# Transposing x3 by DMA instead of TensorE in a four-layer conditional residual stack

## The chip, the cores and the metric

The program runs on one core of one Trainium2 chip. Its time is the device time of one execution in microseconds, compared as the median of several runs. A core has five engines that work side by side, each with its own row of instructions: TensorE (PE, its weight loads shown apart as PEld), VectorE (DVE), ScalarE (ACT), GpSimd (POOL) and SyncE (SP, which here only issues transfers). They meet through semaphores. Transfers run on sixteen DMA engines, fed here from two queues: SP's (q1) and ScalarE's (q10).

## The reference, cut to what matters

64 tokens, each a 64 x 1024 block of float32, go through four residual layers, whose weights depend on indices of the token:

```
x = x + einsum('bct,bcd->bdt', x, W0[id])                 # layer 0: 64x64 matrix of the token
x = x + x @ W1.T + (x @ A1[label]) @ B1.T * 0.5           # layer 1: one matrix and a low-rank term
x = x + x @ W2[id].T                                      # layer 2: one of 16 1024x1024 adapters
x = x + x @ W3.T + 2 * gated low-rank experts(x)          # layer 3: one matrix, top-2 of 8 experts
```

## The kernel before, in words

The tokens are sorted by adapter and taken two at a time: 32 tiles of 128 rows by 1024 columns. Within a tile x1, x2 and x3 are the results of layers 0, 1 and 2, and the output is that of layer 3. Every product with a 1024 x 1024 matrix is made with float16 operands split in a high and a low half (three matmuls for one). So ahead of layers 1, 2 and 3 the rows of x1, x2 or x3 are scaled, split in two float16 halves (`parts`) and transposed (`x1T`, `x2T`, `x3T`), since TensorE contracts over partitions.

The order of the work is written out by hand for each engine. The loop body of TensorE for tile t is: layer 1 of tile t (line 1125 on: projection with A1, 24 products for the first 512 columns, the transposes of x3 of tile t-1, 18 products, the low-rank transpose, 6 products, the low-rank term), then layer 3 of tile t-1 (line 1163 on: the projection that reads x3T first, layer 0 of tile t+1, products, gates), then layer 2 of tile t (line 1253).

A split goes through three engines: VectorE adds and takes the row maximum (`split_scale`), ScalarE writes the high half (`high_part`, L463), VectorE the low half (`split_low`, L742). After that x1 and x2 are transposed by a DMA that ScalarE issues (`transpose_parts`, line 479, DMA at L485), and x3 by sixteen transposes of TensorE into PSUM (`transposes`, L1084) with two copies of ScalarE behind them (`copy_transposed`, L476 and L477). Which of the two is used is told by `on_tensor` (line 269); `parts_before` (line 466) uses it to know what must be done before `parts` is written again.

The adapters of layer 2 are 4 MB of float32 each. SP loads one in four chunks of 1 MB into `raw` (`load_adapter`, DMA at L326); ScalarE bounds it and writes its high part (`high_adapter`, L426), VectorE its low part (`adapter_low`, L675), a chunk at a time. In the loop SP's row for tile t is: x and W0 of tile t+1, a second adapter of tile t if there is one, the first adapter of tile t+1 if it is new, the store of tile t-1. SP has no wait on the splits of x; the chunks wait only until the chunk that was in `raw` has been split. Fourteen adapters are loaded from the loop on (and just ahead of it), so some tiles have a load in them, some have a split, some both and some neither.

`tile_end` (line 585) is ScalarE's part from the high half of x3 to the copy of the low-rank transpose (`copy_lowT`, L490); where the next tile's adapter is new, three chunks of its high part stand in it too.

Of the kernel before, what the change touches and what calls it, by code (L numbers as in the profile page):

```python
# [26 lines left out]
def cond_stack_kernel(nc, x, ids, W0, W1, A1, B1, W2, W3, A3, B3, shape_consts, out):  # L27
# [11 lines left out]
    NT = B * C // P  # L39
# [12 lines left out]
    with ExitStack() as ctx:  # L52
# [6 lines left out]
        def sem(name):  # L59
            return ctx.enter_context(nc.semaphore(name))  # L60
# [149 lines left out]
        xT_done = [sem(f"x{n}T_done") for n in (1, 2, 3)]  # L210
# [21 lines left out]
        def at_adapter(prior, later):  # L232

            return prior + (4 if later else 3)
# [12 lines left out]
        def new_adapter(engine, u, which):  # L247


            flag, r, sl = ((N_1, R_1, SL_1), (N_2, R_2, SL_2))[which]  # L250
            return (engine.value_load(ctl[0:1, flag, bass.ds(u, 1)], min_val=0, max_val=1),  # L251
                    engine.value_load(ctl[0:1, r, bass.ds(u, 1)], min_val=0, max_val=NT),  # L252
                    engine.value_load(ctl[0:1, sl, bass.ds(u, 1)], min_val=0, max_val=1))  # L253
# [4 lines left out]
        def is_last(u):  # L258
            return isinstance(u, int) and u == NT - 1
# [5 lines left out]
        def xT_of(n, u):  # L265

            return xT[0] if n == 2 and is_last(u) else xT[n]

        def on_tensor(n, u):


            return n == 2 or isinstance(u, int) and u == 0

        def unscale_of(n, u):
            column = 3 if n == 2 and is_last(u) else n
# [146 lines left out]
        def _(act):  # L422
            def high_parts(chunks, src, dst, n, scale_ap, done):
                for c in chunks:
                    at, m = c * WCHUNK, min(n, c * WCHUNK + WCHUNK)
                    nc.scalar.activation(dst(at, m), src[:, at:m], ACT.Copy, scale=scale_ap).then_inc(done, 1)  # L426
# [9 lines left out]
            def bound_adapter(prior, later, over, chunks=range(NCHUNK)):  # L436

                i = at_adapter(prior, later)
                for c in chunks:
                    if c == 0:  # L440

                        act.wait_ge(wscale_ready, i)
                    else:

                        act.wait_ge(partmax_ready, i * UNITS + c)
                    bound_chunk(c, raw, WN, raw_chunks(raw_before(prior, later))[c], over, c)

                act.drain()

            def high_adapter(prior, slot, later, chunks):  # L450


                act.wait_ge(wscale_ready, at_adapter(prior, later) + 1)
                high_parts(chunks, raw, lambda c, m: w2[:, bass.ds(slot * (2 * WN) + c, m - c)], WN,
                           wscale[:, bass.ds(slot + SLOT, 1)], whi_ready)

            def high_part(n, u):

                act.wait_ge(scale_ready[n], u + 1)
                if not (isinstance(u, int) and u == 0 and n == 0):  # L460

                    act.wait_ge(*parts_before(n, u))
                nc.scalar.activation(parts[:, HI, :], (x1, x2, x3_of(u))[n], ACT.Copy, scale=scale[:, n:n + 1]  # L463
                                     ).then_inc(hi_ready[n], 1)
# [7 lines left out]
                return (xT_done[before], v + 1) if on_tensor(before, v) else (xT_ready[before], v * 16 + 16)  # L472

            def copy_transposed(n, u):
                act.wait_ge(xT_done[n], u + 1)
                nc.scalar.copy(xT_of(n, u)[:, HI], psT[:, HI])  # L476
                nc.scalar.copy(xT_of(n, u)[:, LO], psT[:, LO]).then_inc(xT_ready[n], 16)  # L477

# [9 lines left out]
            def copy_lowT(u):  # L488
                act.wait_ge(lowT_done, u + 1)
                nc.scalar.copy(lowT[:, :], psU[0:3 * R1, 0:P]).then_inc(lowT_copied, 1)  # L490
# [74 lines left out]
            n, prior, slot = new_adapter(act, 1, 0)  # L565
# [20 lines left out]
            def tile_end(t, n, prior, slot, unbounded):  # L586

                with act.If(n > 0):

                    act.wait_ge(l3_done, t)  # L590
                    bound_adapter(prior, True, over_x3T, unbounded)

                high_part(2, t)
                with act.If(n > 0):
                    high_adapter(prior, slot, True, [0, 1, 2])
                copy_transposed(2, t)
                copy_lowT(t + 1)

            n, prior, slot = new_adapter(act, 2, 0)
# [460 lines left out]
        def _(pe):  # L1060
# [15 lines left out]
            def transposes(n, u):  # L1076
                pe.wait_ge(hi_ready[n], u + 1)
                pe.wait_ge(lo_ready[n], u + 1)
                if n:

                    pe.wait_ge(*((xT_ready[n - 1], 16) if isinstance(u, int) and u == 0 else (xT_ready[2], u * 16)))
                for part in (HI, LO):
                    for k in range(K):
                        last = nc.tensor.transpose(psT[:, part, k, :], parts[:, part, k * P:k * P + P], identh[:, :])  # L1084
                last.then_inc(xT_done[n], 1)

            def projection(xt, w, n, done):

                for k in range(K):
                    for i, (xp, wp) in enumerate(PASSES):  # L1090
                        last = nc.tensor.matmul(psS[:, 0:n], xt[:, xp, k, :], w[:, wp, k * n:k * n + n],  # L1091
                                                start=(k == 0 and i == 0), stop=(k == K - 1 and i == 2))
                last.then_inc(done, 1)

            def product(xt, w, n, blocks):

                for k in blocks:
                    for i, (xp, wp) in enumerate(PASSES):
                        nc.tensor.matmul(psY[:, n * BANK:n * BANK + BANK], xt[:, xp, k, :],  # L1099
                                         w[:, wp, k * D + n * BANK:k * D + n * BANK + BANK],  # L1100
                                         start=(k == 0 and i == 0), stop=False)
# [16 lines left out]
            def low_transpose(t):  # L1118
                pe.wait_ge(low_ready, t + 1)
                nc.tensor.transpose(psU[0:3 * R1, 0:P], lowp[:, :, :].rearrange("p a r -> p (a r)").bitcast(F32), ident  # L1120
                                    ).then_inc(lowT_done, 1)
# [6 lines left out]
            def layer1(t, tiles_before):  # L1128
                pe.wait_ge(xT_ready[0], t * 16 + 16)
                if tiles_before == 2:  # L1130

                    pe.wait_ge(hg_ready, t - 1)
                projection(xT[0], a1, N1, la1_done)
                if tiles_before == 2:

                    pe.wait_ge(out_ready, t - 1)
                product(xT[0], w1, 0, range(K))
                transposes(2, t - 1)
                product(xT[0], w1, 1, BEFORE)
                if tiles_before == 2:  # L1140

                    pe.wait_ge(hgT_copied, t - 1)
                low_transpose(t)
                product(xT[0], w1, 1, AFTER)
                low_rank1(t)
# [233 lines left out]
```

## Time and profile before

| | |
|---|---|
| median of 3 runs | 1465.32 us (1461.06 to 1467.15) |
| span of the profiled execution, from the first to the last instruction | 1461.8 us |
| TensorE busy | 1294.2 us, 89% of the span |
| VectorE, ScalarE busy | 791.4 us (54%), 493.0 us (34%) |
| DMA transpositions | 31 of x1, 31 of x2, median 4.5 and 4.3 us from issue to landing |
| adapter and weight chunks into `raw` | 68 of 1024 KB, median 6.7 us from issue to landing |
| moved by q1 and q10 | 112.36 MB and 32.51 MB |

The time of the profiled execution outside the profile is not recorded apart; its span is 3.5 us below the median of the runs. Busy shares are averages over the span. The start, up to about 200 us, is filled with the preparation of weights; from there to about 1387 us the tiles follow each other.

### The profile page before, as it was taken

Reading aid. Unit: us, or ns where it says so; the run is one execution under the profiler, and the core shown is the slowest. Engines: PE = TensorE matmul, PEld = TensorE weight load, DVE = VectorE, ACT = ScalarE, POOL = GpSimd, SP = SyncE. Lnnn points to the kernel's source line nnn. Section 1 sums busy time; section 2 is a strip of 40 time slices with the busy share of each in tenths; the row PEclk is TensorE's granted clock in tenths of the full one; section 3 lists DMA queues with packets and bytes.
Section 4 is the critical chain, followed back from the end, with each engine's and each line's share of the span. In section 5 each row is a group of like instructions: output and inputs, shape, how many; then the busy total and the mean of one; then the engine's idle time right before and its main releaser. Section 6 shows DMA issues by size and latency. Waiting matters only on the chain.

```text
span 1461.8 us, 25450 instructions
## 1 busy us (share of the span) xinstructions
PE 1294.2 (89%) x7476; PEld 675.6 (46%) x7477; DVE 791.4 (54%) x1716; ACT 493.0 (34%) x542; POOL 13.2 (1%) x46
## 2 busy tenths in 40 slices
PE   1355498999999999999999989999999999989977
PEld 0223254554554454554555445454555445545534
DVE  1663645545744755545654665555744765557452
ACT  1544415114313324114213441514213441543331
POOL 0000000000000000000000000000000000000000
PEclk8577799999999999999999999999999999999989
DMA  8055342243225152253226425244226325452501
GB/s 306 16 111 110 84 147 44 58 147 84 58 58 167 23 170 44 58 173 58 58 60 171 138 50 173 44 137 95 58 58 173 129 49 173 93 134 58 158 15 30
DMA packets 155754, 145.21 MB, mean 99 GB/s; under 512 B 137712, under 2 KB 137840, under 8 KB 146512
## 3 DMA queue, kind: packets, MB, share of 16 engines
q1 hardware_dynamic: 26768, 112.36, 24.9%
q10 hardware_dynamic: 128960, 32.51, 13.2%
q8 instruction: 14, 0.23, 0.1%
q14 instruction: 12, 0.10, 0.0%
HBM read 95.57 MB, written 16.78 MB: 77 GB/s over the span
## 4 chain that ended last, share of the span: by engine, by line
issue 84%; PE 7%; POOLq 6%; DMA 1%; DVE 1%; ACT 0%; POOL 0%; DVEq 0%; ACTq 0%
PE psY L1099 4%; PE psZ L1202 2%; POOLq L397 1%; POOLq L252 1%; POOLq L253 1%; POOLq L251 1%; POOLq L256 1%; PE psS L1091 1%; DMA x1T<-parts 1%; POOL wall L398 0%; PE psY L1113 0%; PE psT L1084 0%; DMA x2T<-parts 0%; POOLq L414 0%; ACT x1T L433 0%
## 5 line engine op out<-in xcount | busy, mean ns | idle before, releaser
L1099 PE MATMUL psY<-w,x1T 128*128 128x512 f16 x1584 | 365.6, 386 | 0.0
L1099 PE MATMUL psY<-w,x3T 128*128 128x512 f16 x1488 | 331.3, 379 | 1.8 <-DVE xs L757 1.8
L1202 PE MATMUL psZ<-w,x2T 128*128 128x512 f16 x1200 | 266.3, 382 | 1.7 <-DMA x2T<-parts 1.7
L463 ACT ACTIVATE parts<-xs,scale 128x1024 f16<-128x1024 f32 x96 | 110.3, 1148 | 383.3 <-DVE scale L713 383.2
L1099 PEld LDWEIGHTS psY<-w,x1T 128*128 128x128 f16 x1584 | 155.9, 100 | 174.5 <-issue 12.7
L1099 PEld LDWEIGHTS psY<-w,x3T 128*128 128x128 f16 x1488 | 145.5, 98 | 180.7 <-issue 14.2
L1202 PEld LDWEIGHTS psZ<-w,x2T 128*128 128x128 f16 x1200 | 116.2, 99 | 146.5 <-issue 12.5
L770 DVE SCALAR_TENSOR_TENSOR xs<-psZ,unscale,xs 128x1024 f32<-128x1024 f32 x32 | 41.1, 1284 | 255.4 <-PE psZ L1202 161.2
L426 ACT ACTIVATE w<-raw,wscale 128x2048 f32 (+1 forms) x68 | 132.6, 1994 | 105.6 <-DVE wscale L664 82.9
L742 DVE SCALAR_TENSOR_TENSOR parts<-xs,scale,parts 128x1024 f16<-128x1024 f32 x96 | 123.1, 1282 | 78.3 <-ACT parts L463 78.3
L675 DVE SCALAR_TENSOR_TENSOR w<-raw,wscale,w 128x2048 f32 (+1 forms) x68 | 157.0, 2349 | 15.1 <-issue 14.5
L708 DVE TENSOR_REDUCE rowmax<-xs 128x1 f32<-128x1024 f32 x96 | 117.1, 1220 | 2.8
L1091 PE MATMUL psS<-a,x1T 128*128 128x160 f16 (+1 forms) x792 | 66.5, 246 | 47.4 <-DMA x1T<-parts 37.7
L757 DVE SCALAR_TENSOR_TENSOR xs<-psY,unscale,xs 128x1024 f32<-128x1024 f32 x32 | 41.0, 1282 | 107.8 <-PE psY L1113 107.5
L1084 PE MATMUL psT<-identh,parts 128*128 128x128 f16 x544 | 40.1, 233 | 66.9 <-DVE parts L742 54.5
L1091 PEld LDWEIGHTS psS<-a,x1T 128*128 128x128 f16 x792 | 60.4, 104 | 60.1 <-issue 36.8
L1208 PE MATMUL psZ<-w,x2T 128*64 128x512 f16 x576 | 66.0, 391 | 18.1 <-issue 18.1
L1084 PEld LDWEIGHTS psT<-identh,parts 128*128 128x128 f16 x544 | 35.4, 105 | 80.7 <-issue 76.9
L636 DVE TENSOR_SCALAR wflip<-wall 128x1 int32<-128x1 int32 x20 | 3.1, 154 | 125.1 <-POOL wall L398 125.1
L1073 PE MATMUL psZ<-xs,w 128*128 128x512 f32 x128 | 63.6, 620 | 5.8 <-DMA w<-in_W 5.8
L433 ACT ACTIVATE x3T<-raw 128x2048 bf16<-128x2048 f32 x28 | 53.5, 1910 | 43.9 <-issue 43.5
L494 ACT CAST hgT<-psU 128x256 fp32r<-128x256 f32 x32 | 11.9, 372 | 149.0 <-PE psU L1160 147.0
(136 smaller groups left out, 904.9 us busy)
## 6 DMA issues: line engine op xcount, KB each, us to landing
raw<-in_W SPq DMA_DIRECT2D x68, 1024.0 KB, 6.7
xs<-in_x SPq DMA_DIRECT2D x64, 256.0 KB, 3.6
out<-xs SPq DMA_DIRECT2D x64, 256.0 KB, 3.2
w<-in_W SPq DMA_DIRECT2D x4, 1024.0 KB, 7.3
w<-in_W SPq DMA_DIRECT2D x64, 16.0 KB, 2.4
xs<-in_A SPq DMA_DIRECT2D x1, 640.0 KB, 4.6
xs<-in_A SPq DMA_DIRECT2D x1, 544.0 KB, 5.4
x3T<-in_B SPq DMA_DIRECT2D x1, 512.0 KB, 14.1
```

What stands on the lines that cost most here:

```text
L426: nc.scalar.activation(dst(at, m), src[:, at:m], ACT.Copy, scale=scale_ap).then_inc(done, 1)
L433: nc.scalar.activation(over[:, 0:m - at], src[:, at:m], ACT.Abs, accum_out=partmax[:, column:column + 1]).then_inc(partmax_ready, adds)
L463: nc.scalar.activation(parts[:, HI, :], (x1, x2, x3_of(u))[n], ACT.Copy, scale=scale[:, n:n + 1]).then_inc(hi_ready[n], 1)
L675: nc.vector.scalar_tensor_tensor(out=lo(c, m), in0=src[:, c:m], scalar=scale_ap, in1=hi(c, m), op0=ALU.mult, op1=ALU.subtract).then_inc(lo ...
L708: nc.vector.tensor_reduce(rowmax[:, n:n + 1], src, X, ALU.max, apply_absolute_value=True).then_inc(scale_chain[n], 1)
L742: nc.vector.scalar_tensor_tensor(out=parts[:, LO, :], in0=src, scalar=scale[:, n:n + 1], in1=parts[:, HI, :], op0=ALU.mult, op1=ALU.subtra ...
L1073: last = nc.tensor.matmul(psZ[:, cols], w0[:, :], xin[:, cols], start=True, stop=True)
L1084: last = nc.tensor.transpose(psT[:, part, k, :], parts[:, part, k * P:k * P + P], identh[:, :])
L1091: last = nc.tensor.matmul(psS[:, 0:n], xt[:, xp, k, :], w[:, wp, k * n:k * n + n], start=(k == 0 and i == 0), stop=(k == K - 1 and i == 2))
L1099: nc.tensor.matmul(psY[:, n * BANK:n * BANK + BANK], xt[:, xp, k, :], w[:, wp, k * D + n * BANK:k * D + n * BANK + BANK], start=(k == 0 an ...
L1202: last = nc.tensor.matmul(psZ[:, cols], xT[1][:, xp, k, :], weights2(v, wp, k, n), start=start, stop=stop)
L1208: last = nc.tensor.matmul(psZ[rows, cols], xT[1][:, xp, k, rows], weights2(slot, wp, k, n), start=start, stop=stop)
```

## The change

`on_tensor` tells now that x3 of the first and of the last tile alone is transposed by TensorE; for the thirty tiles between, `transpose_parts` issues a DMA from ScalarE's queue. The transposes go from TensorE's layer 1 (but for the first time), the two copies go from ScalarE, and in `tile_end` the DMA stands between the first and the second of the three chunks of the adapter's high part. The next writer of `parts` waits for the DMA to land instead of the transposes.

```
@@ on_tensor
-            return n == 2 or isinstance(u, int) and u == 0
+            return isinstance(u, int) and (u == 0 or n == 2 and u == NT - 1)
@@ copy_transposed
-                act.wait_ge(xT_done[n], u + 1)
+                act.wait_ge(xT_done[n], 2 if is_last(u) else u + 1)
@@ tile_end
                 high_part(2, t)
                 with act.If(n > 0):
-                    high_adapter(prior, slot, True, [0, 1, 2])
-                copy_transposed(2, t)
+                    high_adapter(prior, slot, True, [0])
+                transpose_parts(2, t)
+                with act.If(n > 0):
+                    high_adapter(prior, slot, True, [1, 2])
                 copy_lowT(t + 1)
@@ layer1
                 product(xT[0], w1, 0, range(K))
-                transposes(2, t - 1)
+                if tiles_before == 1:
+                    transposes(2, 0)
                 product(xT[0], w1, 1, BEFORE)
```

TensorE's row in the loop, from the projection of layer 1 to that of layer 3 (x1T with A1, then x3T with A3; psT is the PSUM of the transposes, lowp and lowT the low-rank term). Before:

```order
L1091 MATMUL psS<-a,x1T 128x160 x24
L1099 MATMUL psY<-w,x1T 128x512 x24
L1081 REGISTER_ALU
L1084 MATMUL psT<-identh,parts 128x128 x16
L1099 MATMUL psY<-w,x1T 128x512 x18
L1119 REGISTER_ALU
L1120 MATMUL psU<-consts,lowp 96x128
L1099 MATMUL psY<-w,x1T 128x512 x6
L1113 MATMUL psY<-b,lowT 128x512 x2
L1148 REGISTER_ALU
L1091 MATMUL psS<-a,x3T 128x136 x24
```

The transposes stand between 24 and 18 products. The same row of TensorE after, with the line numbers of the changed kernel:

```order
L1093 MATMUL psS<-a,x1T 128x160 x24
L1101 MATMUL psY<-w,x1T 128x512 x42
L1121 REGISTER_ALU
L1122 MATMUL psU<-consts,lowp 96x128
L1101 MATMUL psY<-w,x1T 128x512 x6
L1115 MATMUL psY<-b,lowT 128x512 x2
L1151 ISA
L1093 MATMUL psS<-a,x3T 128x136 x24
```

They are gone and the 42 products stand together; the reader of x3T keeps its place. ScalarE's row in `tile_end`, from the first chunk of the adapter's high part (w from raw, skipped where no adapter is new) to lowT. Before:

```order
L426 ACTIVATE w<-raw,wscale 128x2048
L426 ISA
L426 ACTIVATE w<-raw,wscale 128x2048
L426 ISA
L426 ACTIVATE w<-raw,wscale 128x2048
L594 UNCONDITIONAL_BRANCH
L476 COPY x3T<-psT 128x1024
L477 COPY x3T<-psT 128x1024
L490 CAST lowT<-psU 96x128
```

The copies stand behind all three chunks. The same row of ScalarE after, where `waited` is the small copy ahead of the DMA:

```order
L426 ACTIVATE w<-raw,wscale 128x2048
L594 UNCONDITIONAL_BRANCH
L483 COPY waited<-onecol 128x1
L485 DMA_TRANSPOSE x3T<-parts 128x16x128
L597 COMPARE_AND_BRANCH
L453 REGISTER_ALU
L426 ISA
L426 REGISTER_ALU
L426 ACTIVATE w<-raw,wscale 128x2048
L426 ISA
L426 ACTIVATE w<-raw,wscale 128x2048
L597 UNCONDITIONAL_BRANCH
```

The DMA has moved ahead of the second and third chunk, and the copies are gone; lowT follows behind the last branch.

## Rows read from the trace of the kernel before

**Rows 1.** Stretches of the span: busy time (instructions) of each engine, clock, DMA share.

```profile
core 0: us, PE busy (x) PEld busy (x) DVE busy (x) ACT busy (x) POOL busy (x), PEclk, DMA share, GB/s
200.00:1387.00 1187.00, 1141.92 (x6637) 596.69 (x6635) 662.94 (x1451) 395.74 (x452) 7.79 (x26) 0.99 0.39 98
```

**Rows 2.** Timeline of a plain tile: start, duration, engine, line, operation, [idle before <-releaser].

```profile
599.88 1.83 PE L1091 MATMUL psS<-a,x1T 128*128 128x160 f16 x24
...
604.37 1.28 DVE L742 SCALAR_TENSOR_TENSOR parts<-xs,scale,parts 128x1024 f16<-128x1024 f32 x1 [0.89 <-ACT parts L463]
...
606.73 1.06 PE L1084 MATMUL psT<-identh,parts 128*128 128x128 f16 x16
...
607.62 4.05 PE L1099 MATMUL psY<-w,x1T 128*128 128x512 f16 x18
...
613.38 1.59 PE L1091 MATMUL psS<-a,x3T 128*128 128x136 f16 x24
```

**Rows 3.** Timeline of a tile that splits an adapter.

```profile
565.75 5.79 ACT L426 ACTIVATE w<-raw,wscale 128x2048 f32 x3 [4.60 <-DVE wscale L664]
...
567.26 1.06 PE L1084 MATMUL psT<-identh,parts 128*128 128x128 f16 x16 [3.24 <-DVE parts L742]
...
568.65 6.88 DVE L675 SCALAR_TENSOR_TENSOR w<-raw,wscale,w 128x2048 f32 x3 [0.46 <-issue]
...
573.24 0.26 ACT L490 CAST lowT<-psU 96x128 fp32r<-96x128 f32 x1
...
575.45 1.28 DVE L757 SCALAR_TENSOR_TENSOR xs<-psY,unscale,xs 128x1024 f32<-128x1024 f32 x1
```

**Rows 4.** Timeline of ScalarE: what followed two transpositions of x1.

```profile
794.46 1.91 ACT L433 ACTIVATE x3T<-raw 128x2048 bf16<-128x2048 f32 x1 [1.86 <-issue]
350.46 1.91 ACT L433 ACTIVATE x3T<-raw 128x2048 bf16<-128x2048 f32 x1 [4.44 <-issue]
```

**Rows 5.** The DMA transpositions' line, L485: landing after issue.

```profile
DMA to landing us min/median/max: 4.2/4.4/26.8
```

**Rows 6.** Timeline of three tiles with an adapter load: loads, low half, x3T's reader.

```profile
191.07 2.29 SPq L326 DMA_DIRECT2D raw<-in_W  x4
195.04 1.28 DVE L742 SCALAR_TENSOR_TENSOR parts<-xs,scale,parts 128x1024 f16<-128x1024 f32 x1 [0.81 <-ACT parts L463]
204.24 1.59 PE L1091 MATMUL psS<-a,x3T 128*128 128x136 f16 x24
...
522.14 1.28 DVE L742 SCALAR_TENSOR_TENSOR parts<-xs,scale,parts 128x1024 f16<-128x1024 f32 x1 [0.90 <-ACT parts L463]
525.32 2.30 SPq L326 DMA_DIRECT2D raw<-in_W  x4
531.06 1.60 PE L1091 MATMUL psS<-a,x3T 128*128 128x136 f16 x24
...
643.50 1.28 DVE L742 SCALAR_TENSOR_TENSOR parts<-xs,scale,parts 128x1024 f16<-128x1024 f32 x1 [0.90 <-ACT parts L463]
644.53 2.28 SPq L326 DMA_DIRECT2D raw<-in_W  x4
652.42 1.60 PE L1091 MATMUL psS<-a,x3T 128*128 128x136 f16 x24
```

**Rows 7.** The transposition of x1 among loads at the start; two stretches.

```profile
93.45 6.69 SPq L336 DMA_DIRECT2D raw<-in_W  x4
96.68 1.47 ACTq L485 DMA_TRANSPOSE x1T<-parts  x1
123.55 2.71 PE L1091 MATMUL psS<-a,x1T 128*128 128x160 f16 x19 [18.33 <-DMA x1T<-parts]
...
110.00:115.00 5.00, 0.00 (x0) 0.00 (x0) 0.00 (x0) 0.00 (x0) 0.00 (x0) 0.50 1.01 97
644.50:657.00 12.50, 12.50 (x85) 7.04 (x84) 4.42 (x12) 3.34 (x4) 0.00 (x0) 1.00 0.83 336
```

**Rows 8.** A transposition beside a store, TensorE's restart, and the clock behind it.

```profile
670.77 3.70 ACTq L485 DMA_TRANSPOSE x1T<-parts  x1
680.30 2.41 PE L1091 MATMUL psS<-a,x1T 128*128 128x160 f16 x24 [2.17 <-DMA x1T<-parts]
681.30:684.80 3.50, 3.50 (x19) 2.11 (x17) 0.34 (x3) 1.15 (x1) 0.00 (x0) 0.51 0.00 0
```

## The prediction

> **What bounds the kernel now.** I read the stretches first. Through the loop TensorE is busy 1141.92 of 1187 us at a granted clock of 0.99 [rows 1], so a tile costs what TensorE has to do plus the little it waits; whatever leaves or enters its row counts in full. Then the timeline of one plain tile [rows 2]: the low-rank projection starts at 599.88, sixteen transposes of x3 stand at 606.73, the products go on at 607.62, and the first reader of x3T, the projection of layer 3, starts at 613.38, without a wait. Third, a tile in which a new adapter is split [rows 3]: there TensorE waits 3.24 us for the low half, and the transposed bias row (lowT) comes only at 573.24, because ScalarE has first three weight parts (5.79 us) and two copies in its row. Last, the queue's own timeline, for what moves while x3T would move [rows 6].
>
> **What the change removes.** For 30 of the 32 tiles the sixteen transposes go: 607.62 - 606.73 = 0.89 us of TensorE each [rows 2]. The two copies out of PSUM go from ScalarE; in a plain tile they hid under the products.
>
> **What it adds in a plain tile.** One DMA transposition, issued by ScalarE when the low half is done (604.37 + 1.28 = 605.65), after a copy of one column and a drain, for which I allow 0.3 us. The sixty-two such DMAs of the kernel before land after 4.4 us in the middle [rows 5]: 605.95 + 4.4 = 610.4. The reader would now want x3T at 613.38 - 0.89 = 612.5. So 2.1 us of slack, and the products of layer 1 hide it. Gain 0.89 us in each of the five plain tiles: -4.5 us. Without that cover it would cost the landing, 4.4 us, per tile.
>
> **What it adds in a tile that splits an adapter** (14 of them, one per load of the loop). The row of ScalarE becomes: first part, DMA, parts two and three, lowT. The first part ends at 565.75 + 5.79/3 = 567.68. Issuing a transposition holds ScalarE itself: the next instruction started 1.86 us later in the clean case and 4.44 us later where the queue was busy [rows 4]. With 0.2 us for the small copy, parts two and three start at 569.8 and end at 573.6; lowT then, against 573.24: 0.4 us late. VectorE's low parts feel it more: part two can start at 571.7, and two of 2.29 us end at 576.3, where the three ended at 568.65 + 6.88 = 575.53; behind them stands the addition that makes x2 (575.45), for which TensorE's products of layer 3 wait. Late by 0.8 us. Bounds: a gain of 0.89 if neither is last, a loss of 3.0 with the busy queue. No transfer of SP is in flight there, so I take 0.8: 14 x 0.8 = +11 us.
>
> **What it adds where an adapter is being loaded.** This is the term that decides. The chunks of the next adapter (four of 1 MB) are issued by SP early in a tile. Of the 14 loads in the loop three go chunk by chunk, late in the tile. The other eleven go at once, and each meets the new DMA. Five are like the load at 644.53: the low half ends at 643.50 + 1.28 = 644.78, the transposition would be issued at 645.1, and SP issues its four from 644.53 on in 2.28 us, so the transposition falls between the second and the third. Five are like the load at 525.32: the low half ends at 523.42, the transposition goes out at 523.7, 1.6 us ahead of the load. One, at 191.07, is 5.2 us ahead of its tile's low half (196.32) [rows 6].
>
> What a transposition costs inside such a load, the trace of before shows once. At 96.68 x1T is issued among four chunks that SP issues from 93.45 on, and TensorE starts on x1T at 123.55: 26.87 us. Alone the queue moves 336 GB/s for the 12.5 us of a load; in the shared stretch it moves 97 [rows 7]. So the two do not add up, they slow each other. The bounds of one landing are thus 4.2 us (the cleanest) and 26.87. The one row with a transposition among such chunks is the long one, and I take it where the order is the same:
> - Five tiles: 645.1 + 26.87 = 672.0 against the 652.42 at which the reader now starts: 19.5 us each, +98 us.
> - Five tiles with a head start of 1.6 us: that is 36% of a clean 4.4 us; I let the other 64% take 64% of 26.87, 17.1 us. It lands at 525.3 + 17.1 = 542.4, against 531.06: 11.4 us each, +57 us. Bounds: none lost (523.7 + 4.4 is before 531.06) and 19.5.
> - The one at 191.07: all four chunks are ahead, done 12.5 us later at 203.6; then at most 4.4: 208 against 204.24, with part of the 4.4 under the load: +3 us.
>
> A long wait also costs clock. After a wait of 2.17 us for x1T TensorE restarts at 680.30 and is granted 0.51 for 3.5 us (the 1.2 GHz level) [rows 8], so half of 3.4 us is lost: 1.7. Behind such a restart stand 14 us of layer 3's products with nothing to hide it: ten tiles, +17 us.
>
> **The sum.** -4.5 + 11 + 98 + 57 + 3 + 17 = +181.5 us on a span of 1461.8: 1643.3. The median of the runs shown is 1465.3, 3.5 us above the span for what lies around it. So 1647 us.
>
> **A page against the row.** The Trainium skill, "DMA: Bandwidth & Descriptors", section "Queues, rings and completion order", says that each DMA engine goes round-robin over the queues that have work, one packet at a time. By this a transposition beside a load would get its turn at every packet and take about twice its clean time; the row at 123.55 shows six times. By the rule the sum is that of rival A, by the row it is mine.
>
> **Rivals.**
> - A, fair sharing. For it: x1T issued at 670.77, beside the store of a tile and the loads of x, is read at 680.30, 9.53 us later [rows 8], so sharing need not cost 27 us. Against it: a store and the loads of x are 0.5 MB each, and here 4 MB are in the way. Then the five tiles read at 645.1 + 9.5 = 654.6, 2.2 late, the other five at 533.2, 2.1 late: 22 us; with 17 of clock, 11, 3 and -4.5 it is +48: 1514 us.
> - B, the other side: TensorE's time is all that counts, and the change is faster. The mechanism is the plain tile's, in all 30: 30 x 0.89 = 27 us off, 1438. It decides at one point: in the tile at 644.53 x3T must land within 6.4 us (from 645.1 to 651.5, the earlier time of the reader), and ScalarE's hold at the issue must not reach lowT. For it: the clean landing of 4.4. Against it: the 9.53 us of [rows 8] with a fraction of the traffic, and the hold of 1.86 us where the queue was free [rows 4].
> - C, the transfer hides but the hold doesn't: -0.89 in 16 tiles, +0.8 in 14, together -3: 1462, no change.
> - D, worse: transposition and load share 97 GB/s until both are through: 4.7 MB are 48 us a tile, 41 late in ten tiles, some +430: 1895. Against it: the long row ended after 26.87 with part of the load before it.
>
> **How the numbers follow.** My forecast has a chance of 0.58, with a range of its own from 1560 to 1725 (ten tiles late by 7 to 22 us); A has 0.25 (1490 to 1550), B 0.07, C 0.06, D 0.04. The predicted time is 1647. A range from 1490 to 1725 leaves out B, C and D, 0.17, and a little of the ends. Within 0.5% (7 us) a measurement of this kernel cannot tell a change from none. Faster by more: B and a little of C, 0.08. Same: most of C, 0.06. Slower: 0.86.
>
> **What would show it.** In the profile after: waits of the layer-3 projection (psS from x3T) for the DMA of x3T, some ten in the loop, five of about 20 us and five of about 11, none in plain tiles; the landing of the x3T transpositions split into 4.4 and over 15 us; the adapter's chunks landing late beside them; a granted clock of about half for some 3.4 us after each; a plain tile 0.9 us shorter; a splitting tile with ScalarE idle ("issue") for about 1.9 us behind the DMA. I am wrong if x3T lands within 7 us beside a load: then A, B or C holds. If the long waits are there but few, the count is wrong; if the splitting tiles lose more than 1 us, the hold of ScalarE is.

## The result, and the profile after

The changed kernel took 1542.11 us (median of 4 runs, 1526.88 to 1544.48) against 1466.24 us of the kernel before on the same chip: a ratio of 1.0496, with a 95% interval from 1.0442 to 1.0549. So it is slower, by about 76 us, where 182 had been forecast. The profiled execution has a span of 1541.4 us, 79.6 more than before.

The page of the kernel after, part 1 and two groups of part 5:

```profile
PE 1297.5 (84%) x6996; PEld 672.9 (44%) x6997; DVE 793.3 (51%) x1716; ACT 440.9 (29%) x512; POOL 13.2 (1%) x46
...
L1093 PE MATMUL psS<-a,x3T 128*128 128x136 f16 x744 | 73.1, 279 | 36.2 <-DMA x3T<-parts 36.2
L1115 PE MATMUL psY<-b,lowT 96*128 96x512 f32 x64 | 28.8, 537 | 58.1 <-ACT lowT L490 57.9
```

TensorE has 480 instructions fewer and is yet busy 3.3 us longer: part of its work ran at half clock. It waits 36.2 us for x3T, and 58 us for lowT. Before, its waits for these two came to 0.4 us; it waited instead for the low half of x3, ahead of the transposes, 29.2 us in sum over the 14 splitting tiles. Sorted by what was waited for (total us, times, longest):

```profile
PE psY L1115 <- ACT lowT L490: 57.9, 18, 4.4
...
PE psS L1093 <- DMA x3T<-parts: 36.2, 7, 9.9
...
ACT lowT L490 <- issue: 35.9, 4, 9.9
```

Of the first row 45.5 us belong to the splitting tiles and 12.0 to three tiles with a load. The second row is the tiles with a load, the one at 191.07 among them. The third is ScalarE standing still behind the issue of a transposition, so that in three of these tiles lowT came late as well.

Where the time went, as sums over tiles. A tile's time is here the distance from its first product on x1T to the next tile's, in the two timelines; each sum is after less before, over the tiles named.

| tiles | count | forecast, clock included | measured |
|---|---|---|---|
| plain | 5 | -4.5 | -4.45 |
| splitting | 14 | +11 | +29.2 |
| load around the DMA | 5 | +98 + 8.5 | +43.3 |
| load 1.6 us behind the DMA | 5 | +57 + 8.5 | +6.7 |
| the load at 191.07 | 1 | +3 | +6.3 |

Timelines of the kernel after. First a tile whose load surrounds the DMA, then one whose load starts 1.6 us behind it, then the one tile of that kind in which the load came only 0.17 us behind:

```profile
323.27 2.33 SPq L326 DMA_DIRECT2D raw<-in_W  x4
323.91 1.66 ACTq L485 DMA_TRANSPOSE x3T<-parts  x1
337.72 2.90 PE L1093 MATMUL psS<-a,x3T 128*128 128x136 f16 x24 [7.18 <-DMA x3T<-parts]
...
548.60 1.81 ACTq L485 DMA_TRANSPOSE x3T<-parts  x1
550.24 2.67 SPq L326 DMA_DIRECT2D raw<-in_W  x4
555.07 1.60 PE L1093 MATMUL psS<-a,x3T 128*128 128x136 f16 x24
...
1028.59 1.35 ACTq L485 DMA_TRANSPOSE x3T<-parts  x1
1028.76 2.34 SPq L326 DMA_DIRECT2D raw<-in_W  x4
1045.10 2.11 PE L1093 MATMUL psS<-a,x3T 128*128 128x136 f16 x17 [9.88 <-DMA x3T<-parts]
```

The three landings are at most 337.72 - 323.91 = 13.8 us, under 6.5 us (no wait; 4.6 by the trace's landing) and 16.5 us. The forecast had 26.87 for the first and 18.7 for the second ([rows 6, 7] and a head start). And the load hardly suffered: in this tile its last chunk landed 10.8 us after its issue, where it took 10.3 before. The stretch of the first (columns as in [rows 1]), and behind it the queues between 327 and 335.5 us (packets, MB, share of the sixteen engines' time):

```profile
323.00:336.00 13.00, 7.54 (x36) 3.45 (x33) 4.58 (x11) 0.45 (x2) 0.00 (x0) 0.92 0.91 342
...
q1 hardware_dynamic: 464, 3.33, 94.7%
q10 hardware_dynamic: 467, 0.12, 6.2%
```

342 GB/s moved, as by a load alone [rows 7]. 464 packets of the load stand against 467 of the transposition: one for one. But a packet of the load has 3.33 MB / 464 = 7.2 KB on the mean (by the trace's records 512 of a load have 8192 bytes and 64 have 4), one of the transposition 0.12 MB / 467 = 257 bytes, so the transposition gets 3.5% of the bytes. It crawls until the load is through and then ends within two microseconds of the load's last packet.

A splitting tile after (compare [rows 3]), and the stretch between layer 3's first projection and its products, after and then before:

```profile
590.06 2.00 ACT L426 ACTIVATE w<-raw,wscale 128x2048 f32 x1 [4.90 <-DVE wscale L666]
592.20 1.90 ACTq L485 DMA_TRANSPOSE x3T<-parts  x1
594.46 3.89 ACT L426 ACTIVATE w<-raw,wscale 128x2048 f32 x2 [2.32 <-issue]
598.26 0.24 ACT L490 CAST lowT<-psU 96x128 fp32r<-96x128 f32 x1
598.55 1.22 PE L1115 MATMUL psY<-b,lowT 96*128 96x512 f32 x2 [3.87 <-ACT lowT L490]
599.58 2.94 PE L1093 MATMUL psS<-a,x3T 128*128 128x136 f16 x24
602.00 1.28 DVE L759 SCALAR_TENSOR_TENSOR xs<-psY,unscale,xs 128x1024 f32<-128x1024 f32 x1 [0.73 <-issue]
602.32 2.61 PE L1075 MATMUL psZ<-xs,w 128*128 128x512 f32 x4
...
599.60:604.50 4.90, 4.90 (x29) 3.77 (x29) 4.13 (x3) 0.81 (x1) 0.00 (x0) 0.58 0.00 0
...
574.10:577.30 3.20, 3.20 (x29) 2.16 (x29) 3.17 (x3) 2.00 (x1) 0.00 (x0) 1.00 0.00 0
```

ScalarE's hold is there as forecast (2.32 us). lowT did not come much later: over the 14 tiles the time to the low-rank term even fell by 1.5 us in sum, though the sixteen transposes that went would alone have taken 12.5 us from it. The 29 matmuls behind it take 4.90 us at a clock of 0.58 where they took 3.20 at 1.00. Before, TensorE idled 3.24 us in the middle of layer 1, ahead of the transposes, and had 24 products left; now it does all its products first, idles 3.87 us for lowT, and what stands behind the wait runs at the lower level. From the first projection to the first product of layer 3 the 14 tiles grew by 23.1 us in sum: four fifths of their loss.

Not all of that is the clock. The products of layer 3 write the psY that VectorE's addition for x2 reads, and so cannot start before it ends. Counted from the start of the tile, this addition (L759, at 602.00 above) came 23.8 us later in sum over the 14 tiles, 1.7 us on the mean. In 11 of them the projection runs at the lower clock; in the other three it runs at full clock, and the products then wait 0.83 us for x2. An estimate from these times: had the clock never fallen, the end of the addition alone would have put the products 13 us later than before in sum, of the 25 measured.

### The profile page after: what moved, and what is told of

Read it like the earlier page. It is cut to its first block, busy times and chain, and to the rows that moved or that the text cites. A ratio compares the mean times of both kernels' runs of the same rounds, so it can differ in the third digit from the quotient of the medians.

```text
span 1541.4 us, 24519 instructions
## 1 busy us (share of the span) xinstructions
PE 1297.5 (84%) x6996; PEld 672.9 (44%) x6997; DVE 793.3 (51%) x1716; ACT 440.9 (29%) x512; POOL 13.2 (1%) x46
## 4 chain that ended last, share of the span: by engine, by line
issue 90%; POOLq 6%; PE 2%; DVE 0%; ACT 0%; POOL 0%; DMA 0%; ACTq 0%; DVEq 0%
POOLq L397 1%; POOLq L252 1%; POOLq L253 1%; PE psY L1101 1%; POOLq L251 1%; POOLq L256 1%; PE psZ L1205 1%; POOLq L52 0%; POOL wall L398 0%; POOLq L414 0%; DMA x2T<-parts 0%; ACT w L426 0%; ACTq L485 0%; PE psS L1093 0%; POOLq L404 0%
## 5 line engine op out<-in xcount | busy, mean ns | idle before, releaser
L1101 PE MATMUL psY<-w,x1T 128*128 128x512 f16 x1584 | 353.7, 381 | 0.0
L1101 PEld LDWEIGHTS psY<-w,x3T 128*128 128x128 f16 x1488 | 145.3, 98 | 186.0 <-issue 15.5
L1205 PEld LDWEIGHTS psZ<-w,x2T 128*128 128x128 f16 x1200 | 116.1, 98 | 146.6 <-issue 12.4
L677 DVE SCALAR_TENSOR_TENSOR w<-raw,wscale,w 128x2048 f32 (+1 forms) x68 | 158.2, 2349 | 31.0 <-ACT w L426 16.5
L1093 PE MATMUL psS<-a,x3T 128*128 128x136 f16 x744 | 73.1, 279 | 36.2 <-DMA x3T<-parts 36.2
L759 DVE SCALAR_TENSOR_TENSOR xs<-psY,unscale,xs 128x1024 f32<-128x1024 f32 x32 | 41.1, 1283 | 115.8 <-PE psY L1115 106.2
L1093 PEld LDWEIGHTS psS<-a,x3T 128*128 128x128 f16 x744 | 66.0, 127 | 48.2 <-DMA x3T<-parts 39.4
L1075 PE MATMUL psZ<-xs,w 128*128 128x512 f32 x128 | 74.9, 714 | 6.0 <-DMA w<-in_W 6.0
L1115 PE MATMUL psY<-b,lowT 96*128 96x512 f32 x64 | 28.8, 537 | 58.1 <-ACT lowT L490 57.9
```

The source lines that it names most:

```text
L677: nc.vector.scalar_tensor_tensor(out=lo(c, m), in0=src[:, c:m], scalar=scale_ap, in1=hi(c, m), op0=ALU.mult, op1=ALU.subtract).then_inc(lo ...
L759: nc.vector.scalar_tensor_tensor(out=x2, in0=psY[:, :], scalar=unscale[:, 0:1], in1=x1, op0=ALU.mult, op1=ALU.add).then_inc(x_ready[1], 1)
L1075: last = nc.tensor.matmul(psZ[:, cols], w0[:, :], xin[:, cols], start=True, stop=True)
L1205: last = nc.tensor.matmul(psZ[:, cols], xT[1][:, xp, k, :], weights2(v, wp, k, n), start=start, stop=stop)
```

## Experiments

The line numbers of some of these kernels are shifted by a few lines. Each edit is against the changed kernel, if not told otherwise.

**The load behind the transposition.** SP holds the next adapter until x3T has landed.

```
@@ load_adapter, with sp.If(n > 0)
+                    if behind is not None:
+                        sp.wait_ge(xT_ready[2], behind * 16)
@@ the loop
-                load_adapter(t + 1, 0)
+                load_adapter(t + 1, 0, behind=t)
```

> The changed kernel, but SP starts the next tile's adapter load only when the transposition of x3 in the same tile has landed. Theory Q (order in the queues decides: a transposition issued among or behind a load's chunks lands when the load is through, one issued ahead lands in 4.5 us): the six long waits of the layer-3 projection for x3T (2.8 to 9.9 us, with the clock lost behind them) go, all x3T land in 4.3 us but the one ahead of the loop, the loads start 4 to 5 us later in the tile and still end before they are bounded: some 58 us less, about 1483 us. Rival (the later load makes the adapter late and gives it back in the splitting tile): about 1510 us or more, with ScalarE's bounds waiting for the load.

1476.84 us, a ratio of 1.0086 (1.0058 to 1.0114). The first tile of the three above:

```profile
319.59 1.33 ACTq L487 DMA_TRANSPOSE x3T<-parts  x1
324.19 2.29 SPq L328 DMA_DIRECT2D raw<-in_W  x4
326.05 1.60 PE L1095 MATMUL psS<-a,x3T 128*128 128x136 f16 x24
```

x3T lands in 4.6 us at most (SP's next issue), and no projection of layer 3 waits for it. By kind of tile, against the kernel before: plain -4.5, the ten with loads -5.8, the tile at the start +2.2, splitting +22.3, of which +21.4 in the stretch behind lowT. So the sharing of the DMA engines by load and transposition was some 65 us of the loss, and the splitting tiles are the rest.

**lowT first.** In the splitting tiles lowT is copied ahead of the second and third chunk of the high part.

```
@@ tile_end
                 transpose_parts(2, t)
+                copy_lowT(t + 1)
                 with act.If(n > 0):
                     high_adapter(prior, slot, True, [1, 2])
-                copy_lowT(t + 1)
```

> The changed kernel, but in a tile that splits an adapter ScalarE copies lowT right behind the DMA's issue, ahead of the second and third weight part. Theory H (these tiles lose because lowT stands behind the DMA's issue and two parts, TensorE idles 4 us with all products done and restarts at half clock): TensorE's wait for lowT goes, the projection reads x3T at 14 to 15 us of the tile instead of 16 to 17, no half clock behind: 14 times 1.7 to 2.1 us, about 25 us less, 1517 us. Rival (VectorE's low parts set the pace, since x2 stands behind them): at most 0.5 us a tile, 1535 to 1541 us.

1576.36 us, 1.0736 (1.0689 to 1.0783): slower than both theories had it. The waits:

```profile
PE psY L1101 <- DVE xs L759: 48.5, 15, 4.3
...
PE psS L1093 <- DMA x3T<-parts: 67.2, 21, 9.3
```

The wait for lowT is gone (50 us less up to the low-rank term), but now TensorE waits for x2 (xs), whose addition stands behind the later low parts on VectorE, and in more places for x3T. And because the tiles begin a little otherwise, in three of the five tiles with a head start the transposition lost it (x3T landed after 16.0 to 17.7 us in them; the five tiles lose 30.7 us in sum). **Both edits together** keep the second effect out:

> Both edits: the load behind x3T's landing and lowT ahead of two parts. If the two costs are independent they add: 58 + 25 us less than the changed kernel, about 1458 us, so even with the kernel before or a little faster. If one hides the other (the wait for x3T covering ScalarE's row): about 1470 to 1480 us.

1499.1 us, 1.0233 (1.0202 to 1.0264): the ten tiles with loads gain 8.1 us, the splitting ones lose 45.3 instead of 22.3. Taking the wait for lowT away only brings out the one for VectorE behind it, which is dearer.

**The transposition in SP's queue.** SP issues x3T ahead of the adapter's load, so that ScalarE is not held.

```
@@ the loop of SP
                 tile_loads(t + 1)
+                transpose_x3(t - 1)
                 load_adapter(t, 1)
@@ tile_end
-                transpose_parts(2, t)
```

> The changed kernel, but the transposition of x3 is issued by SP, behind the loads of the next x and W0 and ahead of any adapter load, so that ScalarE isn't held and the load stands behind the transposition in one queue. Theory Q and H: no wait for x3T beyond 1 us, ScalarE's three parts follow each other without the hold of 2.3 us; lowT still stands behind the three parts: P3 of splitting tiles at about 15.5 us, some 60 + 15 to 25 us less than the changed kernel, 1455 to 1468 us. Rival (one queue does not order a load behind a transposition, or SP is held so long that loads and stores come late): 1490 us or more.

1480.22 us, 1.0094 (1.0058 to 1.0131), over the forecast. What it was meant for it did: x3T lands after 4.3 to 4.4 us everywhere, and the splitting tiles lose 1.1 us in all, where the first experiment, whose loads are as late, lost 22.3. Their addition for x2 comes 0.7 us earlier in sum than in the kernel before (20.5 later in the first experiment), and TensorE waits 15.5 us for lowT in them instead of 40.5. So nearly all that these tiles lose goes back to the hold of ScalarE at the issue; how much of it came by the late x2 and how much by the clock behind the wait, this run does not part (the projection still runs at the lower clock in four of them, in nine in the first experiment). But the loads, now behind x3T, meet the transposition of x2, which is issued 5.9 us after the load begins. The addition for x2 in the splitting tile shown before (it starts 18.4 us into the tile, as before the change; 19.6 in the changed kernel), then SP and ScalarE in the tile with a load, and two waits:

```profile
581.00 1.28 DVE L767 SCALAR_TENSOR_TENSOR xs<-psY,unscale,xs 128x1024 f32<-128x1024 f32 x1
...
329.99 2.29 SPq L326 DMA_DIRECT2D raw<-in_W  x4
335.85 6.71 ACTq L494 DMA_TRANSPOSE x2T<-parts  x1
...
ACT parts L472 <- DMA x2T<-parts: 21.9, 14, 2.7
...
ACT hgT L503 <- issue: 60.2, 9, 7.3
```

ScalarE is held for 6.71 us by the issue, and the ten tiles with loads lose 15.8 us. The collision has moved from x3T to x2T.

**The last two chunks late.** This run asks why x3T's landing was half that of the row of x1T [rows 7]. There chunks three and four were issued behind the transposition and about 2 us apart; here SP holds those of the loop until the low-rank transpose is done, about 5 us behind the DMA.

> The changed kernel, but SP issues the third and fourth chunk of the next tile's adapter only when TensorE has made the low-rank transpose of layer 1, some 11 us into the tile: they enter while the transposition of x3 is under way, as at the start of the kernel, where the transposition of x1 took 26.9 us. Theory Q (a transposition moves one small packet for each packet of the load, so it lands 1 to 2 us behind the last chunk, whenever that was issued): x3T lands at 19 to 20 us of the tile, 13 to 15 us after issue, chunks three and four in 5 to 8 us. Theory L (chunks that enter a running transposition and it slow each other, which made the long row): landings of 20 us and more, chunks of 12 us and more, in the five tiles with the load early.

1524.55 us in one run. In the five tiles x3T landed after 12.4, 13.4, 12.1, 15.1 and 16.5 us, and chunks three and four took 8 to 13 us; none came near the 23 us of the start. The long row did not come back. But the first theory is not confirmed either: it had x3T 1 to 2 us behind the last chunk, and x3T landed 2 to 4 us ahead of it. In the first of the five tiles the transposition moved 1820 packets, most of what it has, between 327 and 329 us, while the load's queue moved 25: the first two chunks were through and the last two had hardly begun. So the two shared less time than was meant, and the run does not decide what made the long row.

**TensorE kept busy.** The first experiment, with 40 transposes of the identity (their result is not used) ahead of the wait for lowT in the splitting tiles; then with 18.

```
@@ layer1, on the first experiment
                 product(xT[0], w1, 1, AFTER)
+                if new is not None:
+                    with pe.If(new > 0):
+                        for k in range(40):
+                            nc.tensor.transpose(psT[:, HI, k % K, :], identh[:, :], identh[:, :])
```

> The kernel of the load behind x3T (1476.8 us), but in tiles that split an adapter TensorE runs forty transposes of the identity ahead of its wait for lowT; 2.6 us of work that nothing reads. Theory K (what a splitting tile loses against the kernel before, 1.6 us, is the half clock behind TensorE's idle wait, not the lateness of lowT or x2): the stretch from the projection to the first product goes back from 4.7 to 3.2 us in these tiles: 14 times 1.5, 1456 us. Rival W (x2 or lowT is late by itself): the stretch stays, 1475 to 1480 us, or the forty transposes add to it.

1473.37 us, 1.003 (1.0012 to 1.0049), far over the first forecast and just under the second. The splitting tile shown for the changed kernel:

```profile
566.46 2.40 PE L1153 MATMUL psT<-identh 128*128 128x128 f16 x40
570.00 0.73 PE L1117 MATMUL psY<-b,lowT 96*128 96x512 f32 x2 [1.15 <-ACT lowT L492]
570.58 1.60 PE L1095 MATMUL psS<-a,x3T 128*128 128x136 f16 x24
572.01 1.93 PE L1077 MATMUL psZ<-xs,w 128*128 128x512 f32 x4
573.45 1.28 DVE L761 SCALAR_TENSOR_TENSOR xs<-psY,unscale,xs 128x1024 f32<-128x1024 f32 x1 [0.74 <-issue]
574.80 9.24 PE L1103 MATMUL psY<-w,x3T 128*128 128x512 f16 x42 [0.85 <-DVE xs L761]
```

Here the projection is back at 1.60 us (2.94 above) and the four products behind it at 1.93 (2.61). Over the 14 tiles the projection runs at full clock in 12, where it did in five in the first experiment: the slow stretch is a matter of the idle time ahead of it. But the tiles did not get shorter (they lose 23.2 us, 22.3 in the first experiment). The products of layer 3 now wait for x2, 0.85 us in this tile, and in ten of the 14 there is such a wait. Against the first experiment 8.5 us of the stretch came back over the tiles and 8.0 were lost ahead of it, 5.0 of these in five tiles in which the transposes ran on after lowT was there. So the clock is not the whole of the loss: behind it stands x2, as rival W had it.

> The kernel of e10_keep_busy with 18 identity transposes instead of 40 ahead of the wait for lowT in the splitting tiles (18 x 0.066 us = 1.2 us of TensorE at full clock, so 2 to 2.7 us of the 3.9 us wait stay idle and nothing overruns lowT). K: an idle stretch of 2 to 2.7 us does not cost clock, as the 3.24 us of the kernel before did not, so the 8.5 us of the stretch behind lowT come back without the 8.0 us that the 40 transposes cost ahead of it: 1462 to 1467 us. W: what comes back there is lost again further on, because VectorE's low parts and x2 set the tile's end: 1471 to 1477 us.

1476.75 us, 1.0062 (1.0039 to 1.0084): inside the second forecast. With 18 the waits for lowT are down to 2.1 us on the mean (22.9 in 11, the longest 3.5), and only 3.1 us of the stretch come back. Against the kernel before, the splitting tiles lose 25.5 us, not less than the 22.3 of the first experiment. In eight of the 14 tiles the projection runs at full clock, and in seven of these the products then wait 0.57 to 0.86 us for x2: this is the second theory's reason. In the other six the projection runs at the lower clock, behind waits of 1.90 to 3.43 us, while behind one of 3.45 us it did not. So the premise of the first forecast fell too: waits shorter than the 3.24 us of before did cost clock here. The length of the wait alone does not decide it, and what makes that wait of before harmless is not shown.

**By tile.** The first experiment, and TensorE transposes x3 in the splitting tiles, as before the change; the DMA in the others.

```
@@ tile_end, on the first experiment
                 with act.If(n > 0):
-                    high_adapter(prior, slot, True, [0])
-                transpose_parts(2, t)
-                with act.If(n > 0):
-                    high_adapter(prior, slot, True, [1, 2])
+                    high_adapter(prior, slot, True, [0, 1, 2])
+                    copy_transposed(2, t)
+                with act.If(n < 1):
+                    transpose_parts(2, t)
                 copy_lowT(t + 1)
@@ layer1
+                else:
+                    with pe.If(new > 0):
+                        transposes(2, t - 1)
+                    with pe.If(new < 1):
+                        nc.tensor.transpose(psT[:, HI, 0, :], identh[:, :], identh[:, :]).then_inc(xT_done[2], 1)
```

> x3 transposed by TensorE in the tiles that split an adapter (as before, with the three parts and the two copies), by DMA in the others, and the next adapter's load behind x3T's landing. From the tiles of the runs so far: plain tiles -0.9 each, tiles with a load -0.9 and what the later load does (between -5 and +3 for the ten), splitting tiles as before, one more branch of TensorE per tile (0.1 to 0.3 us): 7 to 12 us less than the kernel before, 1453 to 1459 us. Rival (the branch, or the load's later end, eats it): 1462 to 1468 us.

1451.69 us, 0.9894 (0.9848 to 0.9941): faster than both kernels. A splitting tile of it:

```profile
561.46 1.06 PE L1088 MATMUL psT<-identh,parts 128*128 128x128 f16 x16 [2.36 <-DVE parts L746]
...
567.76 0.73 PE L1117 MATMUL psY<-b,lowT 96*128 96x512 f32 x2
568.34 1.60 PE L1095 MATMUL psS<-a,x3T 128*128 128x136 f16 x24
```

The idle time is ahead of the transposes again, no wait for lowT is left, and the projection takes 1.60 us. The splitting tiles gain 7.1 us against the kernel before, the plain ones 4.2, those with loads 1.6. The time is a little under the first forecast, which took the splitting tiles as unchanged; why they gained is not shown.

**The long row itself.** Three runs ask why x1T took 26.57 us at the start also in the changed kernel. First, SP holds the four chunks of W3 until x1T has landed:

> The changed kernel, in which SP waits at the start, ahead of the four chunks of W3, until x1T of tile 1 has landed. S (the long landing of 26.57 us comes from the load beside it): x1T lands within 6 us of its issue and the four chunks then within 14 us. F (the first DMA transposition of a program is slow whatever stands beside it): x1T lands 15 us or more after its issue, with none of SP's 1 MB chunks beside it. The time is not the question: 1530 to 1550 us.

1532.12 us in one run. x1T and the reader of it:

```profile
95.91 1.45 ACTq L486 DMA_TRANSPOSE x1T<-parts  x1
102.08 2.01 SPq L337 DMA_DIRECT2D raw<-in_W  x4
103.06 1.13 PE L1094 MATMUL psS<-a,x1T 128*128 128x160 f16 x14
```

x1T lands after 6.0 us and is read at 103.06: the neighbour makes the row long. A small transposition ahead of it, so that x1T is not the program's first, did not shorten the row:

> The changed kernel with one small DMA transposition more, of the 128 x 128 identity, issued by ScalarE at the start (about 60 us), ahead of x1T of tile 1, which is so no longer the program's first. F (the first is slow): the small one takes long, or at least x1T of tile 1 lands in 12 to 17 us as beside the loads in the loop. S (what stands beside it at the start): x1T lands again after 24 to 28 us, and chunks 3 and 4 of W3 take over 20. The time: 1530 to 1550 us by both, some 10 us less by F if nothing else of the start sets the end.

1556.26 us in one run; x1T was read at 125.99, 29 us after its issue (at 96.98). (In this run two of the five transpositions with a head start lost it, where one did in the changed kernel. The five tiles lose 20.8 us instead of 6.7, which is about what the run took longer.) Last, SP holds W3 only until the low half of x1 is done:

> The changed kernel, in which SP holds the four chunks of W3 at the start until the low half of x1 of tile 1 is done and then issues them as it does in the loop, all four within about 2.3 us, with x1T of tile 1 issued among them. O (what makes the start's sharing so slow is that chunks 3 and 4 are issued behind the transposition, 2 us apart): x1T lands 12 to 17 us after its issue, as x3T does in the loop, and the load takes under 15 us. P (it is the place in the program: something else that runs at the start): x1T lands after 22 us or more, and chunks 3 and 4 take over 18. The time: 1532 to 1545 us by both.

1519.27 us in one run:

```profile
95.92 4.76 SPq L337 DMA_DIRECT2D raw<-in_W  x4
97.22 1.81 ACTq L486 DMA_TRANSPOSE x1T<-parts  x1
113.76 1.51 PE L1094 MATMUL psS<-a,x1T 128*128 128x160 f16 x10 [9.60 <-DMA x1T<-parts]
```

16.5 us, within what the loop shows: it is not the place in the program. But the reason in the first theory was not tested, since chunks three and four were issued 0.87 and 3.13 us behind the transposition, exactly as at 93.45 [rows 7]; what differs is the first chunk's lead, 1.3 us instead of 3.2. The queues in the long case, from 100 to 118 us of the changed kernel:

```profile
q10 hardware_dynamic: 1878, 0.48, 62.6%
q1 hardware_dynamic: 263, 1.88, 46.7%
```

There the two moved 1878 packets and 263, seven to one, so the one for one of the loop does not hold here. One packet of the transposition took 0.626 x 16 x 18 us / 1878 = 96 ns; in the loop 0.062 x 16 x 8.5 / 467 = 18 ns. What makes each packet five times as long with the longer lead stays open.

**Both together.** The kernel by tile, and W3 behind x1T:

> e6_by_tile with the wait of e12_w3_behind_x1T ahead of W3. Of the two starts, x1T of tile 1 was read at 122.94 us in the changed kernel and at 103.07 in e12, and the span was 11 us shorter. The gain at the start is kept: 1439 to 1445 us. Rival: W3 lands later and holds up tile 0's layer 3, so that the start is as long as before: 1449 to 1454 us.

1445.73 us, 0.9858 (0.9827 to 0.989): the fastest of all, a little above the range of the first forecast. TensorE starts on x1T 19.6 us earlier than in the kernel by tile, and 13.8 of them are lost again before the end of that tile: the transposes of tile 0's x3 and the low-rank term stand behind the preparation of W3, which is now later.

## Why the prediction was off by more than half

The direction was right, and the forecast of 1647 was 105 us too high. The errors partly cancel, which is luck: the ten tiles with a load were put 122 us too high (172 for 50.0), the splitting tiles 18 too low (11 for 29.2).

**Right.** The plain tile: 0.89 us each, nothing else. The mechanism where a load is under way: x3T shares the DMA engines with it, TensorE waits for x3T, and restarts at half clock; taking the sharing away took away 65 us. ScalarE's hold of about 2 us at the issue. The tile at 191.07 was late, by 6.3 us instead of 3.

**The step that failed** is "the one row with a transposition among such chunks is the long one, and I take it where the order is the same". The order was the same, the timing was not: at 93.45 the four chunks were issued over 6.69 us and the first led the transposition by 3.2 us; in the loop they go out in 2.28 us with a lead of 0.6. At the start itself a lead of 1.3 us in place of 3.2 made 16.5 us of the 26.6 (the last of the three runs on the long row); what in the timing does it stays open. With 13.8 us in place of 26.87, the reader stands at 337.72 where that of before, at the same distance from the load's issue as in [rows 6] (652.42 - 644.53 = 7.89, and 323.27 + 7.89 = 331.16), would stand at 331.2: 6.5 us late, and 1.7 for the clock: 8.2 of the 8.7 us a tile measured (43.3 in five), where 19.5 + 1.7 stood in the sum. [Rows 8] with 9.53 us, set aside as the smaller neighbour, was the nearer of the two.

**The head start** failed by the same step, and more. I let what was left of the transposition after 1.6 us go at the slow rate. It went on as if alone, and landed after 4.6 to 4.8 us in four of the five tiles; the load paid with about 1 us. That is the sign which the prediction had named for being wrong, x3T landing within 7 us beside a load. So the order of two issues within 2 us decides over some 12 us: in the fifth tile, with a lead of 0.17 us, x3T landed after 16.5 us, and that tile is the whole loss of its kind.

**Round-robin.** The rule that the prediction set against its row (the Trainium skill, "DMA: Bandwidth & Descriptors", section "Queues, rings and completion order": one packet at a time from each queue that has work) agrees with the loop, if the profile's packets are those of the rule: 464 packets to 467. At the start the same count is 1878 to 263, which does not fit it. What I derived from it was wrong. One packet each is a fair share only between packets of one size; with 8 KB against 256 bytes the transposition waits for nearly the whole load, and the load hardly notices. Worked out so after the result, it gives the rest of the load's 12.5 us, 11.9, and about 2 behind it: close to the 13.8 measured. Rival A's time, 1514, came from another row and was nearer than mine for no reason of the rule. That its interval, 1490 to 1550, holds the result is luck too: it had 2.2 us late and 1.7 of clock a tile where 8.7 were measured, and 11 us for the splitting tiles.

**The splitting tile** was the second term that failed, in its size. The prediction had the mechanism: ScalarE's hold at the issue makes VectorE's low parts late, and behind them x2, for which the products of layer 3 wait; with the issue given to SP the loss is 1.1 us. But x2 was late by 1.7 us on the mean where the row had 0.8: 1.2 in the tile of [rows 3], up to 3.9 in others, and that one tile stood for 14. What I did not see is that with the transposes gone TensorE's idle time moves from the middle of layer 1 to its end, and that the stretch behind it then runs at the lower clock in 11 of the 14 (0.58 in the tile shown). The 1.7 us of clock behind a wait stood in my sum for the ten tiles with a load; the same row [rows 8] belonged to these too. Together 2.1 us a tile, 29.2 in 14. The two parts do not simply add, since x2 would hold the products by some 13 us in sum also at full clock, and filling the wait gave nothing back over the tiles (the experiments with identity transposes).

## What to carry to other kernels

Before a transfer of small packets is put beside a bulk load, look up the packet sizes of both queues in the profile. In the loop here the two queues moved one packet each in turn, so the small transfer ended only when the large one did; a lead of 1.6 us spared it that in four tiles of five, and making the load wait for the transposition took away 65 us. A landing time read from another stage can be off by half (26.87 us for 13.8) where the issues do not stand as close together there as here. Where an engine with other work issues a DMA, follow what its hold makes late in every kind of tile, and not in one. And when an instruction that fills TensorE's row is taken out, ask where its idle time goes: there is the clock behind the wait to count, and the next engine in line, which keeps the tile long when the wait is taken away.

## Not expected of the hardware

- The issue of a transposition held ScalarE for some 9.7 us in three of the five tiles with a load around it (one of them below), and 11.92 us at the start of the run with the small transposition; issues of x3T with no load around them took 1.3 to 2.0 us in the changed kernel. In those tiles TensorE waited first for lowT, behind the issue, and only then for x3T:

```profile
455.44 2.28 SPq L326 DMA_DIRECT2D raw<-in_W  x4
455.96 9.66 ACTq L485 DMA_TRANSPOSE x3T<-parts  x1
465.81 0.26 ACT L490 CAST lowT<-psU 96x128 fp32r<-96x128 f32 x1 [9.91 <-issue]
466.13 0.74 PE L1115 MATMUL psY<-b,lowT 96*128 96x512 f32 x2 [4.01 <-ACT lowT L490]
469.96 2.90 PE L1093 MATMUL psS<-a,x3T 128*128 128x136 f16 x24 [3.09 <-DMA x3T<-parts]
```

- A wait of 3.24 us in the middle of layer 1 left the clock at 1.00 behind it, one of 3.87 us at its end brought it to 0.58, and with 18 small transposes inside the wait six of 14 tiles still ran at the lower clock behind 1.90 to 3.43 us, while one of 3.45 us left it at 1.00.
- The sharing at the start, where a packet of 256 bytes took 96 ns on the mean instead of 18, and both queues together moved 122 to 130 GB/s.
